# Second edge stage of a fused graph network: residual through an identity product, carries one step later

### What is the reference?

```python
rhat = edge_vec / (norm(edge_vec) + 1e-12);  Y1 = sqrt(3) * rhat
w = radial_mlp(edge_length).reshape(-1, 4, 32)
ss, vv = (x_scalar @ W_up0)[senders], (x_vector @ W_up1)[senders]   # scaled by 1/sqrt(32)
m0 = w[:, 0] * ss
m1 = w[:, 1][:, :, None] * ss[:, :, None] * Y1[:, None, :]
m2 = w[:, 2][:, :, None] * vv
m3 = w[:, 3] * (einsum('emc,ec->em', vv, Y1) / sqrt(3))
msg_s = segment_sum([m0, m3], receivers);  msg_v = segment_sum([m1, m2], receivers)
out = [msg_s @ W_out0, msg_v @ W_out1] / sqrt(64) / 16
x = layernorm(x + out)
```

### Which lines change?

The arriving row `bC` is brought into the output's bank by a product with the identity ahead of the two products with `wo`, and the addition L1900 is gone. Statistics and the normalized row read the bank `ps[u][1]` directly. The product with `wup` goes to bank 0, where the transposes were. Carries, the products with `wo`, the statistics, inverse root, shift, normalized row and store each come one step later; the loads of weights, mask and `bS` keep their step.

```diff
--- before.py
+++ after.py
@@ -429,7 +429,7 @@
                                   + (" dst_in*16 S_st*32" if k == 0 else " S_in=dst_in*16"), E) for k in range(4)]
         s0 = signals("nw1=ni*3 nw2=a2*3 cinv h_mm sq2 fg mv1 var1 rs1 xb y st2 mv2 var2 rs2 shift x", E)
         s0d = signals_by_buffer(f"xd_in*{16 * G} x_st*16", E)
-        s1 = signals("redirect=gelu tr xt up rh m0b m1 vr vr01 vr012 m2 h_mm y st1 mv1 var1 rs1 shift x", E)
+        s1 = signals("redirect=gelu tr xt up rh m0b m1 vr vr01 vr012 m2 h_mm st1 mv1 var1 rs1 shift x", E)
         s1d = signals_by_buffer("w_in*16 x_in*16 x_st*16", E)
         s2 = signals("tr xt l_mm r_mm gelu rows_mm fg_mm sq2 mv1 var1 rs1 xb y st2 mv2 var2 rs2 ends=trs shift x", E)
         s2d = signals_by_buffer("x_in*16 x_st*16", E)
@@ -648,7 +648,7 @@
                 sp.dma_start(flat(bB[u]), radial_w[g]).then_inc(s1d["w_in"][u].sem, 16)
 
             def s1_x_load(g, u, use):
-                reuse(sp, s1["y"], g)
+                reuse(sp, s1["h_mm"], g)
                 sp.dma_start(flat(bC[u]), x1_slots[g]).then_inc(s1d["x_in"][u].sem, 16)
 
             def s1_step(at):
@@ -656,10 +656,10 @@
                 at(0, S_load(1))
                 at(0, mask_load(1))
                 at(0, s1_w_load)
-                at(1, s1_x_load)
-                at(3, edge_store(s1["x"], x2_table, s1d["x_st"]))
-
-            pipeline(sp, s1_step, EDGE_GROUPS, 3, -2)
+                at(2, s1_x_load)
+                at(4, edge_store(s1["x"], x2_table, s1d["x_st"]))
+
+            pipeline(sp, s1_step, EDGE_GROUPS, 4, -2)
             slots_done(sp, 1)
 
             def s2_load(g, u, use):
@@ -831,10 +831,10 @@
 
             def s1_step(at):
                 at(-1, gather_src(1, x1_table, s1["tr"]))
-                at(3, rsqrt(0, s1, 1, 1.0, LN_EPS))
+                at(4, rsqrt(0, s1, 1, 1.0, LN_EPS))
                 at(0, s1_redirect)
 
-            pipeline(pool, s1_step, EDGE_GROUPS, 3, -1)
+            pipeline(pool, s1_step, EDGE_GROUPS, 4, -1)
             slots_done(pool, 1)
 
             def s2_step(at):
@@ -1022,9 +1022,9 @@
 
             def s1_step(at):
                 at(0, copy_out(0, xt, s1["tr"], s1["xt"], s1["up"]))
-                at(3, x_of(0, s1, 1, 1, bF, bA2, s1d["x_st"]))
-
-            pipeline(act, s1_step, EDGE_GROUPS, 3)
+                at(4, x_of(0, s1, 1, 1, bF, [ps[u][1] for u in range(U)], s1d["x_st"]))
+
+            pipeline(act, s1_step, EDGE_GROUPS, 4)
             slots_done(act, 1)
 
 
@@ -1260,28 +1260,31 @@
 
             def s1_tr(g, u, use):
                 pe.wait_ge(*segd[1]["src_in"][u](16 * G * (use + 1)))
-                reuse(pe, s1["xt"], g)
+                reuse(pe, s1["m2"], g)
                 transposes(ps[u][0], wide[u]).then_inc(s1["tr"].sem, 1)
 
             def s1_up(g, u, use):
                 pe.wait_ge(*s1["xt"](g + 1))
-                reuse(pe, s1["y"], g)
-                rows_by(ps[u][1], xt[u], wup[:, :]).then_inc(s1["up"].sem, 1)
+                rows_by(ps[u][0], xt[u], wup[:, :]).then_inc(s1["up"].sem, 1)
 
             def s1_h(g, u, use):
+
                 pe.wait_ge(*seg[1]["sums"](SUMS[1] * (g + 1)))
+                pe.wait_ge(*s1d["x_in"][u](16 * (use + 1)))
+                reuse(pe, s1["x"], g)
                 for j in range(G):
-                    pe.matmul(ps[u][1][:, j, :], sums[0][u][:, j, :], wo[0][:, :], start=True, stop=False)
+                    pe.matmul(ps[u][1][:, j, :], ident[:, :], bC[u][:, j, :], start=True, stop=False)
+                    pe.matmul(ps[u][1][:, j, :], sums[0][u][:, j, :], wo[0][:, :], start=False, stop=False)
                     last = pe.matmul(ps[u][1][:, j, :], sums[1][u][:, j, :], wo[1][:, :], start=False, stop=True)
                 last.then_inc(s1["h_mm"].sem, 1)
 
             def s1_step(at):
-                at(2, s1_h)
+                at(3, s1_h)
                 at(0, s1_tr)
                 at(1, sum_runs(1, mid, [2, 3], s1["m2"], None))
                 at(0, s1_up)
 
-            pipeline(pe, s1_step, EDGE_GROUPS, 2)
+            pipeline(pe, s1_step, EDGE_GROUPS, 3)
             slots_done(pe, 1)
 
 
@@ -1866,7 +1869,7 @@
 
             def s1_messages(g, u, use):
                 dve.tensor_copy(rh[u][:, :, :], rhat[:, tiles_of(g), :]).then_inc(s1["rh"].sem, 1)
-                wv, up, md = bB[u], ps[u][1], mid[u]
+                wv, up, md = bB[u], ps[u][0], mid[u]
                 unit = rh[u][:, :, :].unsqueeze(3).broadcast_to((P, G, 3, MUL))
                 dve.wait_ge(*s1["up"](g + 1))
                 dve.wait_ge(*s1d["w_in"][u](16 * (use + 1)))
@@ -1893,21 +1896,14 @@
                 dve.wait_ge(*s1["m1"](g + 1))
                 dve.tensor_tensor(md[:, :, MUL:2 * MUL], wv[:, :, 3 * MUL:4 * MUL], rq[u][:, :, :], ALU.mult).then_inc(s1["m2"].sem, 1)
 
-            def s1_y(g, u, use):
-                dve.wait_ge(*s1["h_mm"](g + 1))
-                dve.wait_ge(*s1d["x_in"][u](16 * (use + 1)))
-                reuse(dve, s1["x"], g)
-                dve.tensor_tensor(bA2[u][:, :, :], ps[u][1][:, :, :], bC[u][:, :, :], ALU.add).then_inc(s1["y"].sem, 1)
-
             def s1_step(at):
                 at(1, s1_messages)
-                at(2, s1_y)
-                at(2, statistics(0, bA2, s1, 1, s1["y"]))
-                at(3, shift(0, s1, 1))
-                at(2, aggregate(0, s1, 1))
-                at(1, carry(1, [2, 3], s1["h_mm"]))
-
-            pipeline(dve, s1_step, EDGE_GROUPS, 3)
+                at(2, carry(1, [2, 3], s1["h_mm"]))
+                at(4, shift(0, s1, 1))
+                at(3, statistics(0, bank(1), s1, 1, s1["h_mm"]))
+                at(3, aggregate(0, s1, 1))
+
+            pipeline(dve, s1_step, EDGE_GROUPS, 4)
             slots_done(dve, 1)
```

### What does the profiler show before the change?

One profiled execution on the slowest core, in us unless ns is written; L12 is line 12 of the kernel. 1 busy time (PEld: TensorE's weight loads), 2 busy tenths in 40 slices (PEclk: granted clock), 3 DMA queues, 4 the chain that ended last, 5 costly groups with the idle time before them and its releaser, 6 DMA issues. The chain is left out here.

```text
span 3394.4 us, 65302 instructions
## 1 busy us (share of the span) xinstructions
PE 2661.6 (78%) x13416; PEld 1825.3 (54%) x13416; DVE 2415.3 (71%) x9641; ACT 1616.1 (48%) x3587; POOL 2499.5 (74%) x3006
## 2 busy tenths in 40 slices
PE   0599999999996777777775777757775799999996
PEld 0366666666664444444444666645553556655563
DVE  6599999999995565656554998946665466666664
ACT  0388888888884333333332232334443344444443
POOL 4488888888885777777775777668876567676774
PEclk9999999999997555555555999989998899999998
DMA  4244444444433445454543777645553333333331
GB/s 120 82 142 143 143 143 141 141 140 140 140 137 109 137 136 147 142 146 142 147 146 111 199 196 192 187 131 151 153 151 109 86 82 86 81 86 89 91 90 37
DMA packets 401363, 438.92 MB, mean 129 GB/s; under 512 B 98859, under 2 KB 256544, under 8 KB 401311
## 3 DMA queue, kind: packets, MB, share of 16 engines
q1 hardware_dynamic: 356191, 354.78, 34.1%
q0 software_dynamic: 43968, 83.05, 9.9%
q10 hardware_dynamic: 1152, 0.52, 0.1%
HBM read 237.28 MB, written 208.53 MB: 131 GB/s over the span
## 5 line engine op out<-in xcount | busy, mean ns | idle before, releaser
L744 POOL TENSOR_TENSOR rstd<-vv,neg_half 128x4 f32<-128x4 f32 x539 | 562.0, 1043 | 45.0
L785 POOL DMA_INDIRECT bA<-x_table,idx x392 | 380.5, 971 | 134.3 <-issue 104.9
L1788 DVE SCALAR_TENSOR_TENSOR sums<-mask,sums,ps 128x128 f32<-128x128 bf16 x980 | 309.4, 345 | 172.2 <-PE ps L1214 156.4
L936 ACT ACTIVATE square<-ps 128x512 f32<-128x512 f32 x294 | 177.6, 604 | 419.9 <-PE ps L1241 292.5
L814 POOL DMA_INDIRECT out<-bF,scat x196 | 196.8, 1004 | 145.0 <-ACT bF L927 100.2
L1240 PE MATMUL ps<-w_center,sums 128*128 128x128 f32 x392 | 154.8, 498 | 184.5 <-DVE sums L1788 184.5
L1643 DVE TENSOR_REDUCE mv<-square 128x4 f32<-128x512 f32 x294 | 196.7, 669 | 121.3 <-ACT square L936 121.3
L785 POOL DMA_INDIRECT bW<-x_table,idx x196 | 201.0, 1025 | 89.5 <-issue 46.5
L1019 ACT COPY xt<-ps 128x512 f32<-128x512 f32 x196 | 113.9, 581 | 312.7 <-PE ps L1091 286.2
L814 POOL DMA_INDIRECT x_table<-bW,scat x196 | 195.0, 995 | 75.8 <-issue 58.7
L1240 PEld LDWEIGHTS ps<-w_center,sums 128*128 128x128 f32 x392 | 97.6, 309 | 277.4 <-issue 227.5
(11 more groups left out here) (313 smaller groups left out, 7838.7 us busy)
## 6 DMA issues: line engine op xcount, KB each, us to landing
x_table<-bF SPq DMA_DIRECT2D x196, 256.0 KB, 2.0
x_table<-bW SPq DMA_DIRECT2D x98, 264.0 KB, 2.4
bA<-in_x SPq DMA_DIRECT2D x98, 256.0 KB
x_table<-bD SPq DMA_DIRECT2D x98, 256.0 KB, 2.7
out<-bO SPq DMA_DIRECT2D x98, 256.0 KB
mask<-goes_on_line SPq DMA_DIRECT2D x196, 128.0 KB
bS<-same_run SPq DMA_DIRECT2D x98, 256.0 KB
bC<-x_table SPq DMA_DIRECT2D x98, 256.0 KB
```

Of the source, the lines that this page charges most:

```text
L744: pool.tensor_tensor(rstd[n][u][:, 0, :], vv[n][u][:, 0, :], neg_half[:, 0:G], ALU.pow).then_inc(s[f"rs{m}"].sem, 1)
L785: pool.indirect_dma_start(out=buf[u][:, j, :], out_offset=None, in_=table_, in_offset=bass.IndirectOffsetOnAxis(ap=idx[u][:, col + j:col + ...
L936: act.activation(flat(target[u]), flat(ps[u][source]), ACT.Square).then_inc(done.sem, 1)
L1788: dve.scalar_tensor_tensor(sums[h][u][:, j, :], mask[u][:, j, :], before, ps[u][b][:, j, :], ALU.mult, ALU.add).then_inc(s["sums"].sem, 1)
```

### How long did it take before?

| | |
|---|---|
| median of 3 runs | 3396.44 us |
| the profiled execution's own time | 3396.29 us |
| its span in the profile | 3394.4 us |
| TensorE busy over the span | 2661.6 us (78%) |
| VectorE | 2415.3 us (71%) |
| ScalarE | 1616.1 us (48%) |
| GpSimd | 2499.5 us (74%) |
| VectorE busy in the stretch 1900 to 2200 us | 270.45 us |
| TensorE, its weight loads | 220.08 us, 203.12 us |
| GpSimd, ScalarE | 219.51 us, 90.77 us |

### What happened to the run time?

Slower: a run takes 3.2% more time than it did.

The changed kernel takes 3504.45 us (median of 4 runs, 3501.56 to 3510.85) against 3397.65 us for the kernel before in the same comparison. The ratio is 1.0324, with a 95% interval from 1.0312 to 1.0336: 106.8 us slower, where 76 us were forecast.

What follows compares the result with a forecast made beforehand. The prediction took a ring over SyncE's in-order loads to bound the second edge stage: 2.54 + 2.16 + 0.15 + 0.46 + 3.7 gives 9.0 us a group, 1.6 more, over some 47 groups 76 us: 3473 us, between 3435 and 3505.

Steps and rivals of the forecast that it cites:

- the ring's sum: Second edge stage, per group: messages, carries, handoff, mask to weight issue and landing one after another, 9.0 us, 1.6 more than before.
- the landing of the weights: Radial weights' load in the second edge stage, from issue to arrival: estimated between 3.2 and 4.5 us, taken as 3.7.
- The other terms of the ring: Per group in the second edge stage: messages 2.54 us, carries 2.16, handoff about 0.15, mask to weight issue 0.46.
- the handoff: Between the carries on VectorE and SyncE's mask load in the second edge stage: about 0.15 us a group, an estimate.
- the issue: On SyncE's queue in the second edge stage, from mask load issue to radial weight issue: 0.46 us a group.
- fits inside and does not bound: TensorE in the second edge stage: about 6.5 us of work a group, within the 9.0 us step.
- about the old pace is left when nothing else moves: Second edge stage, 7.39 us a group before: near even if nothing else moved, GpSimd being about as full as VectorE.

### Where the prediction was right, and the term that it sized too small

The main cause of the 106.8 us is the order of SyncE's queue against the new place of the carries. SyncE issues in order; the mask load waits until the carries of two groups back are done; the radial weights of the next messages stand behind it. With the carries after the messages the loads form a ring: messages, carries, mask issue, weight issue, landing, messages. SyncE's queue waited 0.6 us for the carries in 300 us before and 150.6 us after, and VectorE 118.2 us in the stage for the weights. With the loads of weights and arriving row moved ahead of the mask load, and nothing else touched, the kernel took 3381.76 us, 0.33% less than before (ratio 0.9967, 0.9954 to 0.9981) instead of 3.2% more. The later carries alone, with the addition kept on VectorE and no added product, took 3517.36 us.

The Trainium skill, page "DMA: Bandwidth & Descriptors", section "Anatomy of one DMA — SWDGE (gpsimd) path", says that any semaphore wait happens on the issuing sequencer before dispatch. This trace agrees: the 150.6 us are idle time of SyncE's queue itself, and the weights go out 0.43 us behind the mask.

The step that failed is one term of the ring's sum, the landing of the weights: the forecast took 3.7 us, and the runs show 4.3. Point by point:

- That the ring binds, and that the time rises: right. The forecast had 9.0 us a step, 76 us in all and 3473 us, between 3435 and 3505. Measured were 9.67 us a step, 106.8 us and 3504.45 us; the measured ratio on the first median before, 3396.44 us, gives 3506.5 us.
- The landing of the weights, taken as 3.7 us: mis-sized. The forecast shortened the old 4.5 us because the 256 KB load of the run matrix `bS` would no longer go out just ahead. That load did go out earlier, 4.95 us ahead of the weights instead of 1.16 us in the steps read, and the traffic fell from 195 to 150 GB/s, yet the landing fell only from 4.5 to 4.3 us (medians). Those 0.6 us over 47 steps are 28 of the 31 us missing. With the measured 4.3 us the sum gives 9.6 us a step and 3500 us.
- Why the landing hardly fell: the traces speak against `bS` and point to the mask load. With both loads ahead of the mask load `bS` goes out 0.43 us ahead of the weights, and they land in 3.2 us at 198 GB/s; with only the weights ahead of it, in 3.6 us. In the two kernels with 4.5 and 4.3 us the mask load goes out just ahead of the weights (0.46 and 0.43 us in the steps read). No run changed that alone, so this is argued and not shown.
- The other terms of the ring: messages 2.61 us against 2.54 in the step read, carries 2.16 as forecast, the handoff 0.21 us against 0.15, the issue 0.43 us against 0.46, and 0.08 us between messages and carries that the sum did not have. Together they are small.
- That TensorE, at about 6.5 us of work a group, "fits inside and does not bound": nearly right. Its work is 6.0 us a step at a granted clock of 1.00, with both loads ahead (252.03 us busy in 300 us, at 7.15 us a step). But while 35 of 49 groups waited for the weights, 12 waited for a product of TensorE, 24.4 us together. TensorE began late because the arriving row, also loaded behind the mask, was late (80.7 us of waiting in 300 us), and it then ran partly at the lower clock. With only the weights moved ahead, this second ring kept the kernel at 3452.36 us. The forecast did not follow the arriving row's load.
- That about the old pace is left when nothing else moves, as GpSimd is full: right for the kernel with both loads ahead (7.15 us a step against 7.43), wrong for the identity product with carries in their old step. That alone took 3442.91 us: VectorE's carries then waited for TensorE, and 13 of 34 steps were a further 1.6 us longer with TensorE partly at its lower clock. With the identity product in the kernel the later carries thus do have a use; they only need the loads' order to go with them.

### What carries over to other kernels?

When an operation moves by a step of a software pipeline, list every buffer that it releases, and see on which in-order queue the waiting load stands and what stands behind it: the release of a 128 KB mask here held back two unrelated 256 KB loads. A load that waits for a late release is better issued behind those that are needed soon; that exchange of lines was worth about 120 us in this kernel (3504.45 against 3381.76 us). Whether it would have helped the kernel before, whose mask load hardly waited (0.6 us in 300), was not run. For the landing in a ring, take the measured duration of that transfer; reduce it only for a neighbour that a run has shown to lengthen it.

### What did the runs show of the hardware?

**TensorE's clock after waits.** Two stretches of the changed kernel, in two steps that follow each other (columns: stretch, its length, TensorE, its weight loads, VectorE, ScalarE, GpSimd, granted clock, share of the DMA engines, GB/s):

```profile
2003.00:2008.20 5.20, 4.50 (x40) 4.51 (x41) 5.04 (x18) 0.70 (x2) 3.49 (x6) 1.00 0.57 149
```

```profile
2013.00:2018.40 5.40, 4.38 (x24) 4.38 (x25) 4.74 (x16) 0.00 (x0) 1.37 (x3) 0.68 0.37 128
```

The second follows a wait of 4.27 us for the arriving row. Its granted clock is 0.68 (a mean of the two levels, 1.2 and 2.4 GHz), and the twelve pairs of products ahead of the transposes take 4.40 us (2014.03 to 2018.43). In the first, after a wait of 1.52 us and at 1.00, the same twelve take 2.78 us (2003.70 to 2006.48). The length of the wait alone does not decide it: with the identity product alone, TensorE waited 1.79 us before one group and stayed at 1.00, and 1.82 us before the next and fell. Over 1900 to 2200 us the granted clock was 0.99 in the kernel before, 1.00 with both loads ahead (TensorE 84% busy), and 0.84 to 0.92 in the other four. So waits of TensorE can lengthen the products behind them, in some steps and not in others. By estimate that is what carried the kernel with the identity product alone past its expected range: 13 steps of 34, 1.6 us each, are some 29 us over the stage's 48 steps, and 3442.91 us less 29 is within 3400 to 3430.

**GpSimd's gathers, and what VectorE does beside them.** In the stretch 1900 to 2200 us, before, and then with both loads ahead of the mask load (by line; busy, mean ns, then idle time before):

```profile
L785 POOL DMA_INDIRECT bW<-x_table,idx x156 | 162.3, 1041 | 68.5 <-issue 37.6 <-POOL src_all L830 30.8
```

```profile
L785 POOL DMA_INDIRECT bW<-x_table,idx x156 | 151.6, 972 | 68.4 <-issue 37.6 <-POOL src_all L830 30.8
```

Ahead of its gathers GpSimd waited equally long, and for no other engine. The mean fell by 69 ns, four times a step 0.28 us, just what the step fell, from 7.43 to 7.15 us. So the 13 us by which that kernel beats the one before match the gathers and not the 0.69 us addition taken off VectorE. The mean is 971 to 974 ns in all four kernels of the experiments (both loads ahead, only the weights ahead, the identity product alone, the later carries alone), the last of which still has the addition on VectorE.

The mean hides where the time is. The median gather hardly differs (947 and 944 ns); it is the last of a step's four that is long in the kernel before. One step of it, from first gather to first gather, with the last gather between them and the fifth product or sum of VectorE's messages beside it:

```profile
2004.40 1.07 POOL L785 DMA_INDIRECT bW<-x_table,idx  x1 [0.79 <-POOL src_all L830]
...
2008.28 1.32 POOL L785 DMA_INDIRECT bW<-x_table,idx  x1 [0.31 <-issue]
...
2008.70 0.55 DVE L1887 TENSOR_TENSOR mid<-bB,ps 128x384 f32<-128x384 f32 x1
...
2011.96 1.05 POOL L785 DMA_INDIRECT bW<-x_table,idx  x1 [0.79 <-POOL src_all L830]
```

And with both loads ahead:

```profile
2038.65 1.07 POOL L785 DMA_INDIRECT bW<-x_table,idx  x1 [0.79 <-POOL src_all L830]
...
2041.23 0.55 DVE L1890 TENSOR_TENSOR mid<-bB,ps 128x384 f32<-128x384 f32 x1
...
2042.52 0.95 POOL L785 DMA_INDIRECT bW<-x_table,idx  x1 [0.30 <-issue]
```

GpSimd's step is 7.56 us before, and 7.33 us in the step that follows, where the last gather takes 1.12 us. With both loads ahead it is 7.17 us (the next first gather starts at 2045.82). The steps are longer by what the last gather is longer. In the stretch 1850 to 2215 us of all six kernels, this operation of VectorE (L1887, L1890 or L1888) began 0.35 to 0.63 us after the start of a gather 44 times, 38 of them in the kernel before; 42 of those gathers took 1.10 to 1.53 us, the other two 1.07 and 1.08 us. None of the other 970 took over 1.07 us. So the long gathers belong to one place of VectorE's messages relative to the gather, which the later carries moved. Which of VectorE's neighbouring operations does it, and how, was not tested.
